# A mixture-of-heads attention layer after cross-attention: the loop over pairs laid out over three pairs at once

### Which function is being tuned?

```python
gate_v = jnp.einsum('btc,hec->bthe', x, Ws)
w, sel = jax.lax.top_k(gate_v, K)
wsig = jax.nn.sigmoid(w)
oh = jax.nn.one_hot(sel, E, dtype=x.dtype)
mix_v = jnp.einsum('bthk,bthke->bthe', wsig, oh)
proj_v = jnp.einsum('btc,edc->bted', x, Wv)
v = jnp.einsum('bthe,bted->bhtd', mix_v, proj_v)
scores = jnp.einsum('bhid,bhjd->bhij', q * scale, k)
probs = jax.nn.softmax(scores, axis=-1)
attn = jnp.einsum('bhij,bhjd->bihd', probs, v)
gate_o = jnp.einsum('btc,hec->bthe', x, Wd)
_, sel_o = jax.lax.top_k(gate_o, K)
mask_o = jax.nn.one_hot(sel_o, E, dtype=x.dtype).sum(axis=3)
res = jnp.einsum('bthe,bthd,efd->bthf', mask_o, attn, Wo)
```

### What does the change do?

Each engine's loop body is written anew. Gates and projections are made in the iteration two ahead of a pair's values (before, gates one ahead of its scores and projections in the same iteration as the scores), key products and scores one ahead, masked results and output one behind. There are two scratch tensors of each kind in DRAM, for even and odd pairs, and both are zeroed. The loads and stores of scratch are issued in another order. Several results lie in other PSUM banks. The scaling of the mix weights goes from VectorE to ScalarE, and the heads in `mixs` lie in another order, so that two operations take the place of four. The remaining functions of the diff (`turned_exps`, `exponentials`, `scores_of`, `xn_turn` and the like) hold the operations of before under a name.

```diff
-        dv_dram = nc.dram_tensor("dv_dram", (P, VROW), F16).ap()
-        dm_dram = nc.dram_tensor("dm_dram", (P, OROW), F16).ap()
-        pj_dram = nc.dram_tensor("pj_dram", (P, JROW), F16).ap()
+        dv_dram = [nc.dram_tensor(f"dv_dram{k}", (P, VROW), F16).ap() for k in range(2)]
+        dm_dram = [nc.dram_tensor(f"dm_dram{k}", (P, OROW), F16).ap() for k in range(2)]
+        pj_dram = [nc.dram_tensor(f"pj_dram{k}", (P, JROW), F16).ap() for k in range(2)]
...
-        mixs = sb("mixs", [P, E, 2, 2, H // 2], F16)
+        mixs = sb("mixs", [P, E, 2, H], F16)
+        up_col = sb("up_col", [P, 1])
...
+        def mix_blocks(pair):
+            return bass.AP(tensor=dv_dram[pair % 2].tensor, offset=0, ap=[[GV, NT], [16 * VROW, E], [1, MB]])
...
-            for rows, n in ((dv_dram, VROW), (dm_dram, OROW), (pj_dram, JROW)):
+            scratch = [(rows[k], n) for k in range(2) for rows, n in ((dv_dram, VROW), (dm_dram, OROW), (pj_dram, JROW))]
+            for rows, n in scratch:
...
+            def mixes_out(pair):
+                after(sp, f_mix, pair + 1)
+                after(sp, d_dv, 16 * (pair - 1))
+                sp.dma_start(mix_blocks(pair), mixs[0:NT, :, :, :].rearrange("t e s h -> t e (s h)")).then_inc(d_mixw, 16)
+            def projections_out(pair):
+                after(sp, f_pje, pair + 1)
+                after(sp, f_pjl, pair + 1)
+                after(sp, d_pj, 16 * (pair - 1))
+                sp.dma_start(projected_blocks(pair), pjn[0:NT, :, :, :].rearrange("t e s d -> t e (s d)")).then_inc(d_pjw, 16)
+            def masks_out(pair):
+                after(sp, f_mo, pair + 1)
+                after(sp, d_dm, 16 * (pair - 1))
                 for q in range(NQ):
-                    sp.dma_start(mask_blocks(q), chosen_o[HALF * q:HALF * q + HALF, :, :, :].rearrange("t h n e -> t h (n e)")).then_inc(d_dmw, 16)
-                after(sp, f_mix, i + 1)
-                after(sp, d_dv, 16 * i)
-                sp.dma_start(mix_blocks(), mixs[0:NT, :, :, :, :].rearrange("t e s a k -> t e (s a k)")).then_inc(d_mixw, 16)
-                sp.wait_ge(d_mixw, 16 * i + 16)
-                after(sp, f_vt, i)
-                sp.dma_start(dv_row, dv_dram[:, :]).then_inc(d_dv, 16)
-            def masks_back(i):
-                sp.wait_ge(d_dmw, 64 * i + 64)
-                after(sp, f_a, i)
-                sp.dma_start(dm_row, dm_dram[:, :]).then_inc(d_dm, 16)
-            def projections(i):
-                after(sp, f_pje, i + 1)
-                after(sp, f_pjl, i + 1)
-                after(sp, d_pj, 16 * i)
-                sp.dma_start(projected_blocks(), pjn[0:NT, :, :, :].rearrange("t e s d -> t e (s d)")).then_inc(d_pjw, 16)
-                sp.wait_ge(d_pjw, 16 * i + 16)
-                after(sp, f_vt, i)
-                sp.dma_start(pj_row, pj_dram[:, :]).then_inc(d_pj, 16)
+                    sp.dma_start(mask_blocks(pair, q), chosen_o[HALF * q:HALF * q + HALF, :, :, :].rearrange("t h n e -> t h (n e)")).then_inc(d_dmw, 16)
+            def mixes_in(pair):
+                sp.wait_ge(d_mixw, 16 * pair + 16)
+                after(sp, f_vt, pair)
+                sp.dma_start(dv_row, dv_dram[pair % 2][:, :]).then_inc(d_dv, 16)
+            def projections_in(pair):
+                sp.wait_ge(d_pjw, 16 * pair + 16)
+                after(sp, f_vt, pair)
+                sp.dma_start(pj_row, pj_dram[pair % 2][:, :]).then_inc(d_pj, 16)
+            def masks_in(pair):
+                sp.wait_ge(d_dmw, 64 * pair + 64)
+                after(sp, f_a, pair)
+                sp.dma_start(dm_row, dm_dram[pair % 2][:, :]).then_inc(d_dm, 16)
...
-            for i in range(NP):
-                masks_and_mixes(i)
-                projections(i)
-                if i >= 2:
-                    result_out(i - 2)
-                masks_back(i)
-            result_out(NP - 2)
-            result_out(NP - 1)
+            for i in range(-1, NP + 1):
+                if has(i):
+                    masks_in(i)
+                if has(i + 1):
+                    mixes_out(i + 1)
+                    projections_out(i + 1)
+                    masks_out(i + 1)
+                    mixes_in(i + 1)
+                    projections_in(i + 1)
+                if has(i - 1):
+                    result_out(i - 1)
...
+            def mix_weights(pair):
+                after(act, f_th, pair + 1)
+                after(act, f_mix, pair)
+                act.activation(thp[0:NT, :, :], th[0:NT, :, :], ACT.Identity, bias=up_col[0:NT, 0:1], scale=0.5 * MIX_UP).then_inc(f_thp, 1)
...
+            def turned_values(pair):
+                after(act, f_vt, pair + 1)
+                after(act, f_vv, pair)
+                act.mul(vT[:, :, :, 0:S], ps[:, 6:8, 0:8 * S].rearrange("p b (t h) -> p h b t", h=8),
+                        1.0 / (MIX_UP * PJ_UP)).then_inc(f_vte, 1)
...
+            def iteration(i):
+                if has(i):
+                    turned_exps(i)
+                if has(i + 1):
+                    key_products(i + 1)
+                    high_projections(i + 1)
+                    mix_weights(i + 1)
+                if has(i + 2):
+                    normalise(i + 2)
+                if has(i - 1):
+                    turned_result(i - 1)
+                if has(i):
+                    turned_values(i)
+                    values_out(i)
+                if has(i + 2):
+                    xnT_evac(i + 2)
+                if has(i + 1):
+                    exponentials(i + 1)
+                if has(i - 1):
+                    output(i - 1)
+                if has(i + 2):
+                    gates_out(i + 2)
+                if has(i):
+                    high_results(i)
+                if has(i + 2):
+                    half_turns(i + 2)
...
             def mixing(i):
-                after(dve, f_th, i + 1)
-                dve.tensor_scalar(thp[0:NT, :, :], th[0:NT, :, :], 1.0, 0.5 * MIX_UP, ALU.add, ALU.mult).then_inc(f_thp, 1)
-                dve.wait_ge(f_thp, i + 1)
+                after(dve, f_thp, i + 1)
                 dve.wait_ge(f_mv, i + 1)
                 dve.tensor_tensor(mix[0:NT, :, :], thp[0:NT, :, :], chosen[0:NT, :, :], ALU.mult).then_inc(f_mxx, 1)
-                by_parity = lambda t: t[0:NT, :, :].rearrange("p (k a) e -> p a k e", a=2)
                 after(dve, d_mixw, 16 * i)
-                for a in range(2):
-                    dve.tensor_tensor(mixs[0:NT, :, 0, a, :].rearrange("p e k -> p k e"), by_parity(thp)[:, a, :, :],
-                                      by_parity(chosen)[:, a, :, :], ALU.mult).then_inc(f_mxx, 1)
-                dve.wait_ge(f_mxx, 3 * i + 3)
-                for a in range(2):
-                    last = dve.tensor_tensor(mixs[0:NT, :, 1, a, :].rearrange("p e k -> p k e"), by_parity(mix)[:, a, :, :],
-                                             mixs[0:NT, :, 0, a, :].rearrange("p e k -> p k e"), ALU.subtract)
-                last.then_inc(f_mix, 1)
+                dve.tensor_tensor(mixs[0:NT, :, 0, :].rearrange("p e h -> p h e"), thp[0:NT, :, :], chosen[0:NT, :, :], ALU.mult).then_inc(f_mxx, 1)
+                dve.wait_ge(f_mxx, 2 * i + 2)
+                dve.tensor_tensor(mixs[0:NT, :, 1, :].rearrange("p e h -> p h e"), mix[0:NT, :, :],
+                                  mixs[0:NT, :, 0, :].rearrange("p e h -> p h e"), ALU.subtract).then_inc(f_mix, 1)
...
+            def shares(i):
+                after(dve, f_rs, i + 1)
+                dve.reciprocal(rinv[:, :], rs[:, :]).then_inc(f_ri, 1)
+                after(dve, f_ri, i + 1)
+                after(dve, f_pv, i + 1)
+                after(dve, f_ahi, 2 * i)
+                for b in range(2):
+                    k = slice(K16 * b, K16 * b + K16)
+                    dve.tensor_tensor(attnf[:, k, :], ps[:, 6 + b, :].rearrange("p (k d) -> p k d", d=DH),
+                                      rinv[:, :].rearrange("p (k b) -> p b k", b=2)[:, b, :].unsqueeze(2).broadcast_to((P, K16, DH)),
+                                      ALU.mult).then_inc(f_nrm, 1)
+            def low_results(i):
+                after(dve, f_a, i)
+                for b in range(2):
+                    k = slice(K16 * b, K16 * b + K16)
+                    after(dve, f_nrm, 2 * i + 1 + b)
+                    after(dve, f_ahi, 2 * i + 1 + b)
+                    dve.tensor_tensor(ah[:, k, 1, :], attnf[:, k, :], ah[:, k, 0, :], ALU.subtract).then_inc(f_alo, 1)
+            def iteration(i):
+                if has(i - 1):
+                    low_results(i - 1)
+                if has(i + 1):
                     top_two(i + 1)
                     second(i + 1)
-            dve.wait_ge(c_zero, 21)
+                    mixing(i + 1)
+                    low_projections(i + 1)
+                    differences(i + 1)
+                if has(i):
+                    row_sums(i)
+                if has(i + 2):
+                    low_tokens(i + 2)
+                if has(i):
```

(243 more changed lines are left out.)

169 lines of the change are left out of this document (16 added, 153 removed).

### What does the profiler show before the change?

The page is one execution under the profiler, slowest core; times in us unless marked ns, Lnnn a source line. Parts: engine busy times, 40 slices in busy tenths (PEclk is TensorE's granted clock), DMA queues, the critical chain, the costliest instruction groups (busy, mean ns, idle before and its releaser), DMA issues.

```text
span 484.1 us, 23947 instructions
## 1 busy us (share of the span) xinstructions
PE 394.1 (81%) x10155; PEld 332.6 (69%) x10155; DVE 358.1 (74%) x808; ACT 283.1 (58%) x419; POOL 133.4 (28%) x142
## 2 busy tenths in 40 slices
PE   1877989999999985575988888798888888888855
PEld 1656779888888873364766776676676667766754
DVE  6797779988989825478488769767876976787632
ACT  3585778887887645143555655465455546545523
POOL 7645788898998630000000000000000000000000
PEclk9999999999999997589899999999999999999989
DMA  7962995464530000436446445553644565365540
GB/s 182 365 211 84 327 318 182 156 222 142 191 134 0 1 4 1 107 107 196 113 111 202 111 123 185 147 162 114 202 126 125 169 160 154 109 202 129 144 150 11
DMA packets 63036, 71.16 MB, mean 147 GB/s; under 512 B 41112, under 2 KB 52120, under 8 KB 63000
## 3 DMA queue, kind: packets, MB, share of 16 engines
q1 hardware_dynamic: 63000, 70.66, 48.3%
HBM read 62.52 MB, written 8.12 MB: 146 GB/s over the span
## 4 chain that ended last, share of the span: by engine, by line
PE 40%; DVE 16%; DMA 15%; ACT 12%; issue 9%; SPq 1%; POOL 0%; DVEq 0%; ACTq 0%; POOLq 0%
DMA pj_dram<-ctxf_all 8%; PE ps L1123 5%; DMA ctxf_all<-pj_dram 4%; PE ps L1315 3%; PE ps L1371 3%; ACT pf L586 3%; DMA dv_dram<-mixs 3%; PE ps L1360 3%; PE ps L1322 2%; PE ps L1156 2%; PE ps L1292 2%; PE ps L1170 2%; DVE ah L1051 2%; PE ps L1171 2%; PE ps L1172 2%
## 5 line engine op out<-in xcount | busy, mean ns | idle before, releaser
L1030 DVE TENSOR_TENSOR attnf<-ps,rinv 128x512 f32<-128x512 f32 x32 | 20.6, 686 | 58.7 <-PE ps L1360 55.7
L471 POOL TENSOR_TENSOR nat<-ctxf_all,nat 128x640 f16<-128x640 f32 x32 | 54.8, 1714 | 25.1 <-ACT nat L575 25.1
L1123 PE MATMUL ps<-ident,nat 128*128 128x128 f16 x768 | 57.4, 224 | 5.0 <-DVE ctxT L804 2.6
L477 POOL TENSOR_TENSOR p<-pf,p 128x672 f16<-128x672 f32 x32 | 55.3, 1727 | 18.7 <-ACT p L589 18.7
L1292 PE MATMUL ps<-xn,mT 128*128 128x112 f16 x256 | 40.9, 216 | 16.0 <-issue 12.6
L1123 PEld LDWEIGHTS ps<-ident,nat 128*128 128x128 f16 x768 | 45.7, 100 | 7.7 <-issue 6.1
L575 ACT CAST nat<-ctxf_all 128x1536 f16<-128x1536 f32 x32 | 47.5, 1483 | 5.2 <-DMA ctxf_all<-in_ctx_dram 2.9
L1315 PE MATMUL ps<-ctxf_all 128*64 128x56 f16 x1536 | 29.9, 199 | 19.7 <-DMA ctxf_all<-pj_dram 16.0
L804 DVE COPY ctxT<-ps 128x1024 f16<-128x1024 f16 x64 | 42.4, 682 | 2.7 <-PE ps L1123 2.7
L1315 PEld LDWEIGHTS ps<-ctxf_all 128*64 128x64 f16 x1536 | 28.2, 119 | 22.2 <-issue 22.2
L1294 PE MATMUL ps<-xn,mT 128*128 128x112 f16 x256 | 40.8, 215 | 0.0
(11 more groups left out here) (169 smaller groups left out, 1183.7 us busy)
## 6 DMA issues: line engine op xcount, KB each, us to landing
ctxf_all<-in_ctx_dram SPq DMA_DIRECT2D x32, 704.0 KB
ctxf_all<-dv_dram SPq DMA_DIRECT2D x16, 952.0 KB, 5.1
ctxf_all<-dm_dram SPq DMA_DIRECT2D x16, 896.0 KB, 4.6
ctxf_all<-pj_dram SPq DMA_DIRECT2D x16, 256.0 KB, 2.7
pj_dram<-ctxf_all SPq DMA_DIRECT2D x16, 224.0 KB, 5.5
ctxf_all<-in_ctx_dram SPq DMA_DIRECT2D x32, 46.0 KB
dm_dram<-chosen_o SPq DMA_DIRECT2D x64, 7.0 KB
x_all<-in_x_dram SPq DMA_DIRECT2D x4, 224.0 KB
```

What stands on the lines that cost most here:

```text
L471: pool.tensor_tensor(nat[k][:, 1, 7 * C:], ctxf[k][:, 7 * C:], nat[k][:, 0, 7 * C:], ALU.subtract).then_inc(natlo2, 1)
L477: pool.tensor_tensor(p16[:, 1, :, b, 0:S], pf[b][:, :, :], p16[:, 0, :, b, 0:S], ALU.subtract).then_inc(plo, 1)
L1123: last = pe.transpose(ps[:, (3 * b + c) % 2, :].bitcast(F16)[:, P * (j % 8):P * (j % 8) + P], nat[k][:, j // TK, C * (j % TK):C * (j % TK) ...
```

### How fast was the old version?

| what | value |
|---|---|
| three runs | 484.88, 486.43, 490.49 us (median 486.43) |
| profiled execution | 485.87 us, span 484.1 us |
| TensorE busy | 394.1 us (81%) |
| VectorE busy | 358.1 us (74%) |
| ScalarE busy | 283.1 us (58%) |
| GpSimd busy | 133.4 us (28%) |
| DMA | 71.16 MB, 48.3% of 16 engines' span |
| chain that ended last | PE 40%, DVE 16%, DMA 15%, ACT 12%, issue 9% |

### What was predicted before the run?

A chain through all engines, ended by scratch traffic, was taken to bound the loop. Pairs falling from 16.56 to 14.9 us, times 15, save 25 us, less 1 us fill: 486.4 - 24 = 462 us, 8 in 10 between 449 and 476.

### What happened to the run time?

Faster: a run takes 8.2% less time than it did.

The changed kernel takes 447.45 us (median of 445.57 to 448.91, 4 runs) against 486.69 us, a ratio of 0.918 with a 95% interval of 0.912 to 0.925. The profiled execution took 447.64 us.

The account below looks back on a forecast made before the run.

Parts of the forecast that it names:

- a chain through all engines: Loop over pairs: a chain ended by scratch traffic, not TensorE alone, holds the 16.56 us pair; TensorE is busy 13.6 us.
- The split scratch: Scratch in DRAM: with it split, a pair's write no longer waits for the last pair's read; no separate size given.
- Transfers beside the work of another pair: Loop: making gates, mixes and projections one pair earlier puts write, two loads and their issue, 10 to 11 us, beside another pair.
- The forecast's chain over two pairs: Loop: shares, top-two, mixing, transfers and mixed values take about 29 us over two pairs, 14.5 us each.
- Masked results a pair behind: Loop: masked results go to the next pair, so copying and subtracting shares no longer stands ahead; no separate size.
- The pair's new length: Loop: a pair falls from 16.56 to 14.9 us; 1.66 us times 15 pairs makes 25 us.
- hand-overs: TensorE in the loop: passing between its eleven groups adds about 1 us to 13.6 us of work per pair.
- neither becomes the limit: VectorE loses the mix scaling and two launches, ScalarE gains the scaling; neither limits the loop, VectorE's row about 13 us.
- The start and the end took back: Ends of the loop: the longer fill takes back about 1 us of the 25 us gain.
- VectorE's smaller work: VectorE in the loop: it loses the scaling by the mix constant and two small launches; no separate gain given.
- The second zeroing: Attention part: zeroing a second set of scratch falls there and costs at most 2 us.

### Why the gain came, and why it was larger than predicted

**Main cause.** The gain is that of the new order of work on TensorE, VectorE and ScalarE, and not that of the scratch. The changed kernel with a single scratch of each kind took 446.0 us (447.45 us with two); the kernel before, given two scratches and the new order of transfers but its old order of compute, took 487.6 us against 488.35 us. The new order of compute with the old order of transfers was not run. The new order takes a pair from 16.85 to 14.38 us on average, 32.1 us over the 13 inner pairs, and 10.2 us more at the first and the last interval.

**What bounded the kernel before: right in kind.** The forecast said that a chain through all engines holds the loop and not TensorE alone. TensorE's waits were 29.6 us in 180 us before and are 11.1 us in 175 us after, 2.8 and 0.9 us a pair. That accounts for 1.9 of the 2.5 us a pair. The remaining 0.6 us lies in TensorE's own busy time, an estimate: 150.28 of 180 us at 16.85 us a pair is 14.1 us, and 168.15 of 180 us at 14.38 us a pair is 13.4 us, with 10155 matmuls in the kernel both times. Why the same work counts as less busy time was not taken apart.

**The split scratch: wrong.** The step "a pair's write no longer waits for the last pair's read" named a wait that was not the binding one. Without it the mixed values of the kernel before stopped waiting for transfers, and the second half of the key products waited 1.46 us for the low projections (what the f16 copy of the projections leaves over, subtracted on VectorE) in place of 0.53 us: the wait had only changed its place. The forecast had scratch traffic alone end the chain; two chains ended close together.

**Transfers beside the work of another pair: right in what came of it, not in how.** The forecast had gates, mixes and projections made one pair earlier. Only the projections came clearly earlier: from their start to the mixed values that use them it is 20.2 us after (348.52 to 368.69 us) and 15.7 us before (365.49 to 381.15 us). The mixes end 10.8 us ahead of theirs (343.68 to 354.44 us), and ended 10.6 us ahead before (353.27 to 363.86 us). What changed for the mixes is VectorE's order: from a pair's shares (its attended values divided by the row sums) to the choice of the two best experts, the group ahead of the mixes, it takes 6.03 us before, 441.10 to 447.13 us, and 2.66 us after, 348.27 to 350.93 us:

```profile
441.10 1.29 DVE L1030 TENSOR_TENSOR attnf<-ps,rinv 128x512 f32<-128x512 f32 x2 [3.06 <-PE ps L1360]
...
447.13 0.41 DVE L949 TENSOR_REDUCE m<-g_sb 112x32 f32<-112x256 f32 x1
```

The differences of the scores and the row sums lay between the two before; now they stand behind the mixes. The projections' load lands 1.9 us before it is needed. With the mixes alone moved behind the differences, the loop from mixed values over scores, differences, mixes and transfers closed over a single pair of 17.1 us, and the kernel took 508 us. The forecast's chain over two pairs, from the shares over transfers to mixed values, was put at 29 us and is 26.7 us: from mixed values at 340.15 us to the load, issued one pair of 14.27 us after that at 347.36 us and landed 5.2 us on, at 366.8 us. The Trainium skill, page "DMA: Bandwidth & Descriptors", section "Rules for kernel authors", says to issue a transfer early, compute, and wait late, so that its fixed cost overlaps. The trace agrees: the mixes' write of 56 KB takes 2.1 us in both kernels. Only the queue that issues the transfers waits for it, 0.8 us in 12 pairs after the change and 18.5 us in 11 pairs before.

**Masked results a pair behind: right, but not all of it.** With them put back into their own pair's iteration the kernel took 466.1 us and a pair 15.50 us. So without this lag 1.1 of the 2.5 us a pair are lost. TensorE then waits 0.92 us for the low half of the results, and ScalarE's mix weights, behind the key products, make VectorE wait 1.34 us. Copying and subtracting the shares no longer stands ahead of the masked results, as forecast, but it still stands ahead of the choice of the two best experts, and so inside the chain that sets the pair. The rest of the gain was not split into further parts.

**The pair's new length: the term that was mis-sized.** It was forecast at 14.9 us: TensorE's 13.6 us and about 1 us of hand-overs and waits, with VectorE not the limit. These two make 14.6 us, and the chain over two pairs 14.5 us; for the 0.3 us above that the forecast gave no reason. The 13.6 us came near the 13.4 us of after by luck: it was read from the least busy stretch of the loop before, and over 180 us the loop had 14.1 us a pair. The hand-overs cost nothing that shows: with VectorE's low projections put ahead of the mixes, the kernel took 438.1 us, TensorE was busy 29.86 of 30 us, and a pair took 13.5 us. What sets the 14.27 us of the loop's middle is VectorE's chain from the shares over the two best, the mixes and the low projections to the value turns on TensorE (transposes of the mixed values), for which TensorE waits 0.86 us a pair. So "neither becomes the limit" was wrong, and the price put on the pair was still too high.

**The sum.** A gain of 24 us was forecast and the spans differ by 38.3 us. One pair of 16.56 us was taken for all; the inner pairs took 16.85 us on average and after the change 14.38 us, not 14.9, which makes 32.1 us in place of 13 x 1.66 = 21.6 us. The first and last intervals, 20.04 and 19.86 us before, gave 10.2 us in place of 3.3 us. The start and the end took back 4.0 us in place of 1 us. 10.5 + 6.9 - 3.0 = 14.4 us, the difference. Of the 10.5 us, 3.8 come from the old pair, read too short, and 6.8 from the new one, put too long. The time, 447.45 us, lies below the forecast range of 449 to 476 us.

**VectorE's smaller work: right that it counts little.** With the scaling back on VectorE and four operations in place of two, the kernel took 448.6 us, within the spread of the changed kernel.

**The second zeroing: open.** Pair 0's tokens are normalised at 187.2 us before and at 191.0 us after, and during 60 to 80 us TensorE is busy 14.9 us in place of 18.5 us. But with a single zeroing it was 190.1 us, so the zeroing is not shown to be the cause, nor is another.

### What carries over to other kernels?

When several chains through the same engine have nearly the same length, taking away the last wait only shows the next; read which operation of that engine each of them stands behind, and move that. Put what feeds a long transfer ahead of everything in its engine's order that needs this pair's slow results, as long as another engine does not wait for what it pushes back: with the same work, the kernel took 438 us with the low projections and then the mixes at that place, 447 us with the mixes first, and 508 us with the mixes late. Read the period of a loop from many iterations and its ends, and the busy share from many stretches, not from one.

### What did the runs show of the hardware that was not expected?

Two half-size operations on VectorE cost hardly more than one of full size here, where they do not depend on each other. The mixes' two parts and the low projections start 342.19, 342.96 and 343.30 us with two operations, and 343.56, 344.33 and 344.69 us with four: 1.11 against 1.13 us. The Trainium skill, page "Perfetto Trace Analysis", section "Optimizing Scalar/DVE Operations", gives some 60 ns of overhead for each VectorE operation on SBUF and says that grouping into larger operations can help if the engine is saturated. Two launches fewer would be about 0.12 us by that, an estimate; the traces show 0.02 us for this pair of operations.
